# Layer 0's slot table in a two-layer attention and mixture-of-experts kernel: weighted one-hots in one DVE operation per column, half of the lane one-hots on POOL

**Profiler page.** One profiled execution on the slowest core, in us unless ns is written; L12 is line 12 of the kernel. 1 busy time (PEld: TensorE's weight loads), 2 busy tenths in 40 slices (PEclk: granted clock), 3 DMA queues, 4 the chain that ended last, 5 costly groups with the idle time before them and its releaser, 6 DMA issues.

```text
span 980.1 us, 16548 instructions
## 1 busy us (share of the span) xinstructions
PE 798.0 (81%) x5690; PEld 719.8 (73%) x5690; DVE 629.2 (64%) x1064; ACT 500.4 (51%) x830; POOL 344.8 (35%) x337
## 2 busy tenths in 40 slices
PE   4899999725999999999999999971598538787780
PEld 3567676515999999999999999971476438777780
DVE  4765553566776776767767767734797846555663
ACT  1464654212666666666666666640344216565660
POOL 6455655214212213213113122012321165666650
PEclk9999999855999999999999999995599859999995
DMA  4000000006665656656656657315000035666648
GB/s 148 1 1 1 22 1 22 22 21 230 213 213 182 226 193 195 221 194 205 212 193 211 213 181 223 125 54 172 21 22 21 22 107 175 202 208 205 180 140 273
DMA packets 52484, 134.09 MB, mean 137 GB/s; under 512 B 7137, under 2 KB 21858, under 8 KB 52450
## 3 DMA queue, kind: packets, MB, share of 16 engines
q1 hardware_dynamic: 43618, 109.54, 34.2%
q0 software_dynamic: 8832, 24.13, 7.7%
HBM read 115.29 MB, written 18.35 MB: 136 GB/s over the span
## 4 chain that ended last, share of the span: by engine, by line
PE 40%; issue 13%; DVE 13%; ACT 11%; POOL 10%; another core or an unknown queue 8%; DMA 3%; SPq 1%; ACTq 0%; DVEq 0%; POOLq 0%
PE ps L292 37%; ACT w_hi L674 4%; POOL p_lo L580 4%; DVE hf L1315 2%; POOL oha L598 2%; DVE x_a L981 2%; PE ps L1779 1%; DVE w_lo L964 1%; ACT sg L815 1%; DMA h_lo<-y_d 1%; ACT sg L916 1%; POOL a_lo L559 1%; ACT xe_hi L674 1%; ACT xr L900 1%
## 5 line engine op out<-in xcount | busy, mean ns | idle before, releaser
L292 PE MATMUL ps<-xe_hi,w_hi 128*128 128x256 f32 x920 | 264.5, 287 | 5.0 <-issue 2.0
L292 PE MATMUL ps<-xe_lo,w_hi 128*128 128x256 f32 x920 | 261.8, 285 | 0.4 <-issue 0.4
L292 PE MATMUL ps<-xe_hi,w_lo 128*128 128x256 f32 x920 | 261.7, 284 | 0.3 <-issue 0.3
L964 DVE TENSOR_TENSOR w_lo<-wr,w_hi 128x1024 fp32r<-128x1024 f32 (+1 forms) x184 | 211.3, 1161 | 72.9 <-ACT w_hi L674 72.9
L613 POOL DMA_INDIRECT y_d<-ye,sca x92 | 93.5, 1016 | 340.0 <-ACT ye L831 307.0
L674 ACT ACTIVATE w_hi<-wr 128x1024 fp32r<-128x1024 f32 (+1 forms) x184 | 181.1, 997 | 35.4 <-DMA wr<-in_w 19.8
L292 PEld LDWEIGHTS ps<-xe_hi,w_hi 128*128 128x128 f32 x920 | 178.0, 193 | 12.5 <-DVE hf L1315 5.4
L292 PEld LDWEIGHTS ps<-xe_lo,w_hi 128*128 128x128 f32 x920 | 178.1, 194 | 1.7 <-issue 1.6
L292 PEld LDWEIGHTS ps<-xe_hi,w_lo 128*128 128x128 f32 x920 | 177.9, 193 | 0.5 <-issue 0.5
L292 PE MATMUL ps<-w_hi,h_hi 128*128 128x256 f32 x460 | 133.5, 290 | 1.9 <-DVE h_lo L964 1.4
L292 PE MATMUL ps<-w_hi,h_lo 128*128 128x256 f32 x460 | 130.1, 283 | 4.9 <-issue 4.9
(11 more groups left out here) (289 smaller groups left out, 1307.7 us busy)
## 6 DMA issues: line engine op xcount, KB each, us to landing
wr<-in_w SPq DMA_DIRECT2D x138, 512.0 KB, 5.6
wr<-in_w1gu SPq DMA_DIRECT2D x23, 512.0 KB
wr<-y_d SPq DMA_DIRECT2D x12, 512.0 KB, 5.1
wr<-in_w1d SPq DMA_DIRECT2D x23, 256.0 KB
x_all<-in_x SPq DMA_DIRECT2D x4, 512.0 KB, 5.9
xn_d<-x_b SPq DMA_DIRECT2D x4, 512.0 KB, 3.0
xm_d<-x_b SPq DMA_DIRECT2D x4, 512.0 KB, 2.9
out<-x_all SPq DMA_DIRECT2D x4, 512.0 KB, 5.2
```

The costliest lines, as they stand in the source:

```text
L292: return nc.tensor.matmul(out, w, x, start=start, stop=stop, skip_group_check=True)
L964: return v.tensor_tensor(o, a, b, ALU.subtract)
```

**Old kernel.**

- time, median of 3 runs: 985.21 us (982.59 to 987.25)
- the profiled execution's own time: 982.61 us
- its span: 980.1 us
- mean granted TensorE clock: 0.918 of full speed
- PE busy: 798.0 us, 81%
- DVE busy: 629.2 us, 64%
- ACT busy: 500.4 us, 51%
- POOL busy: 344.8 us, 35%

**Computes.**

```python
def _L0_ffn_ref(x, router_w, gate_w, up_w, down_w):
    xf = x.reshape(-1, H)
    probs = jax.nn.softmax(xf @ router_w.T, axis=-1)
    topk_p, topk_i = jax.lax.top_k(probs, 2)
    topk_p = topk_p / topk_p.sum(axis=-1, keepdims=True)
    for e in range(8):
        sel = topk_i == e
        mask, w_tok = sel.any(axis=-1), (topk_p * sel).sum(axis=-1)
        mean_w = w_tok.sum() / max(mask.sum(), 1)
        h = silu(xf @ gate_w[e].T) * (xf @ up_w[e].T)
        out += mask[:, None] * (h @ down_w[e].T) * mean_w
    return out

x = x + _L0_xattn_ref(_layernorm(x), ctx_1024, ctx_1024, ...)
x = x + _L0_ffn_ref(_layernorm(x), ...)
x = x + _L1_xattn_ref(_layernorm(x), ctx_1024, ctx_1024, ...)
x = x + _L1_ffn_ref(_layernorm(x), ...)
```

**Patch.** For layer 0 alone, DVE no longer makes plain row one-hots: for each of the 32 columns (16 tiles, 2 choices) one `tensor_scalar` compares the row numbers with the column's row and multiplies by its token number, and writes `oha`. DVE's lane one-hots cover tiles 0 to 7; POOL, which no longer multiplies, makes those of tiles 8 to 15 with one `tensor_scalar` per column, and counts them on a semaphore of its own. The order on DVE is: rows of tiles 0 to 7, lanes of tiles 0 to 3, lanes of 4 to 7, rows of tiles 8 to 15, then the expert numbers. The stores of the normalised tokens of both layers count on one semaphore, `xn_st`, where layer 1 had `xm_st`.

```diff
@@ POOL
-            weigh_one_hots(0, r0)
+            pool.wait_ge(r0["place"], 1)
+            for t in range(NT // 2, NT):
+                for c in range(2):
+                    ins = g.tensor_scalar(ohb[:, c, t, :], iota_p[:, :], sb_f[:, c, t:t + 1], None, ALU.is_equal)
+                if t % GT == GT - 1:
+                    ins.then_inc(ob_ok, 1)
             pool.wait_ge(r0["tab"], 1)
...
-            pool.wait_ge(xm_st, 16 * NG)
+            pool.wait_ge(xn_st, 32 * NG)
@@ DVE
+            def mark_rows(h, r):
+
+                for t in range(h * NT // 2, (h + 1) * NT // 2):
+                    for c in range(2):
+                        ins = v.tensor_scalar(oha[:, c, t, 0, 0:SH], iota_h[:, 0:SH], sa_f[:, c, t:t + 1],
+                                              tok1[:, c, t:t + 1], ALU.is_equal, ALU.mult)
+                ins.then_inc(r["oha"], 1)
+
+            def mark_lanes(h):
+
+                for c in range(2):
+                    v.tensor_tensor(ohb[:, c, h * GT:(h + 1) * GT, :], b_row(iota_p[:, :], GT),
+                                    b_tile(sb_f[:, c, h * GT:(h + 1) * GT], P), ALU.is_equal).then_inc(r0["ohb"], 1)
@@ DVE, place
-                for h in range(2):
-                    ts = slice(h * NT // 2, (h + 1) * NT // 2)
-                    for c in range(2):
-                        ins = v.tensor_tensor(oh_a[:, c, ts, :], b_row(iota_h[:, :], NT // 2), b_tile(sa_f[:, c, ts], SH),
-                                              ALU.is_equal)
-                    ins.then_inc(r["place"], 1)
+                if n == 0:
+                    dve.sem_inc(r["place"], 1)
+                    mark_rows(0, r)
+                    mark_lanes(0)
+                    mark_lanes(1)
+                    mark_rows(1, r)
+                else:
+                    for h in range(2):
+                        ts = slice(h * NT // 2, (h + 1) * NT // 2)
+                        for c in range(2):
+                            ins = v.tensor_tensor(oh_a[:, c, ts, :], b_row(iota_h[:, :], NT // 2), b_tile(sa_f[:, c, ts], SH),
+                                                  ALU.is_equal)
+                        ins.then_inc(r["place"], 1)
...
                 v.tensor_copy(eid[n][:, :], eid_f[0:1, :]).then_inc(r["eid"], 1)
-                for h in range(NG):
-                    ts = slice(h * GT, (h + 1) * GT)
-                    for c in range(2):
-                        if n == 1:
+                if n == 1:
+                    for h in range(NG):
+                        ts = slice(h * GT, (h + 1) * GT)
+                        for c in range(2):
                             v.tensor_tensor(oha[:, c, ts, 2, :], oh_a[:, c, ts, :], b_tile(s_lo32[:, c, ts], SH), ALU.mult)
-                        v.tensor_tensor(ohb[:, c, ts, :], b_row(iota_p[:, :], GT), b_tile(sb_f[:, c, ts], P),
-                                        ALU.is_equal).then_inc(r["ohb"], 1)
+                            v.tensor_tensor(ohb[:, c, ts, :], b_row(iota_p[:, :], GT), b_tile(sb_f[:, c, ts], P),
+                                            ALU.is_equal).then_inc(r["ohb"], 1)
@@ TensorE, invert
                     if t % GT == 0:
-                        pe.wait_ge(r["ohb"], 2 + 2 * t // GT)
+                        if r is r1 or t < NT // 2:
+                            pe.wait_ge(r["ohb"], 2 + 2 * t // GT)
+                        else:
+                            pe.wait_ge(ob_ok, 1 + (t - NT // 2) // GT)
```

More of the change, by code:

```diff
@@ L261, in build_program @@
         dn_ok, dt_mm, rc_ok, wd_ok, bc_mm, rb_ok, a_ok, a_hs, a_ls = (sem(n) for n in ("dn_ok", "dt_mm", "rc_ok", "wd_ok", "bc_mm", "rb_ok", "a_ok", "a_hs", "a_ls"))
-        cc_mm, x1_ok, xn_st, xm_st = (sem(n) for n in ("cc_mm", "x1_ok", "xn_st", "xm_st"))
+        cc_mm, x1_ok, xn_st, ob_ok = (sem(n) for n in ("cc_mm", "x1_ok", "xn_st", "ob_ok"))
         lg_mm, lg_ok = sem("lg_mm"), sem("lg_ok")
@@ L444, in _ @@
                 sp.wait_ge(nb["xn"], NG + g + 1)
-                sp.dma_start(rows(xm_d, g), nb["x"][:, :, :]).then_inc(xm_st, 16)
+                sp.dma_start(rows(xm_d, g), nb["x"][:, :, :]).then_inc(xn_st, 16)
             sp.wait_ge(x2_ok, NG - 1)
@@ L476, in _ @@
                 sp.dma_start(rows(out_d, g), group(x_all, g)).then_inc(so_st, 16)
-            for s, v in ((so_st, 16 * NG), (xm_st, 16 * NG), (xn_st, 16 * NG)):
+            for s, v in ((so_st, 16 * NG), (xn_st, 32 * NG)):
                 sp.wait_ge(s, v)
@@ L1361, in group1 @@
                     if d:
-                        dve.wait_ge(xm_st, 16 * (g - 1))
+                        dve.wait_ge(xn_st, 16 * (NG + g - 1))
                     normalise(nb, NG + g - 1, tile_of(g - 1))
```

**Effect.** Run time stayed within half a per cent, up by 0.47%.

The change takes 989.59 us where the kernel before takes 985.2 us, medians of 18 runs each: ratio 1.0047, 95% interval 1.0032 to 1.0061. It is slower by 4.4 us. The prediction had 983.7 us, range 980.5 to 986.8. (In the utilisation rows of the page before, the stretch of the change, 196 to 245 us, is the ninth and tenth digit.)

The account below looks back on a forecast made before the run. The prediction took TensorE's wait for layer 0's slot-table one-hots as the bound, with the stage behind limited by TensorE: table 2.5 us earlier, less 1 us for late weights and shared DMA, net -1.5 us, giving 983.7 us, range 980.5 to 986.8.

Parts of the forecast that it names:

- the price of one column: DVE's weighted row one-hots, layer 0: one operation per column, estimated 0.12 us at 46 columns, 1.9 us for 16.
- The table 2.5 us earlier: Layer 0's slot table, where TensorE waits for the one-hots: both matmul halves end near 226.3, table about 2.5 us earlier.
- Expert numbers near 223.4: On DVE, the numbers releasing the weight loads are written after all one-hots, near 223.4 and not 219.71.
- ACT's copies ending just when the tokens come: ScalarE's weight copies end near 236.1 instead of 232.44, just when the gathered rows would be wanted.
- 1 us for the late weights: Before the first expert tile: later weight loads, with gathers sharing the DMA engines with the weight burst, lose 1 us.
- 16 lane operations at 0.3 us each: POOL's lane one-hots: 4.8 us plus some 3 us of being held up, ending near 224.
- strongest way to the other side: DVE holds POOL up through nearly all 16 operations, table no earlier, weights 3.7 us late: 988 us; no separate chance given.
- Within 0.5%: Whole kernel: time within 0.5% of the kernel before, chance 0.88; faster by over 0.5% 0.06, slower 0.06.

Follow-up runs that it names:

- the second profile of the change: The change itself, unaltered, run and traced once more beside the other follow-up kernels on their chip, against the kernel before: ratio 1.0037 (1.0021 to 1.0053).

**Why the prediction was wrong.**

Distances below are counted from DVE's first maximum over layer 0's router logits.

**The main cause.** The kernel takes 4.4 us more (ratio 1.0047, interval 1.0032 to 1.0061) because the expert numbers, which release the weight loads, are written behind all the one-hots, and these take far longer than forecast: the 32 single-column operations on DVE cost 8.9 us in all (4.35 + 4.55). So the first weight load goes out 8.2 us later (228.89 against 220.71; 8.1 when both are counted from the first maximum). Late loads alone are enough for such a loss: with them delayed by 7.7 us in the kernel before, and the table where it was, the first expert matmul came 4.9 us later and the ratio was 1.0035. And more than half of the loss goes with them: in the change with the expert numbers ahead of the one-hots 2.2 to 2.7 us came back up to the first expert matmul, and the ratio was 1.0013 (0.9997 to 1.0028).

**How the 4.2 us up to the first expert matmul add up.** The slot table is read 1.8 us later (27.0 against 25.2). The gathered tokens take 7.7 and not 6.7 us from the first gather to the transposes, as their DMAs run beside the weights': 1.0. From the transposes to the first matmul it takes 3.9 and not 2.5 us, as ACT is still at its weight copies: 1.4. So in this trace the late table is worth 1.8 and the late weights 2.4. The two are not independent: with early weights the late table costs 2.1, and with a table 1.5 us early, weights 5.6 us late leave a loss of 2.9.

**The step that failed: the price of one column.** I put a DVE operation with two per-partition scalars and 46 columns at 0.12 us, from one with 256 columns at no more than 0.345, and so 16 at 1.9 us. It costs 0.214 with POOL idle and 0.27 to 0.28 beside POOL's operations. The forecast thus took off 0.225 us for 210 columns and left some 0.07 whatever the size. In the trace the four with 256 columns start one each 0.32 us (four in 1.38 us, each 0.41 long), and those with 46 one each 0.214 us. So, if the two forms are alike but for their size, 210 columns are worth 0.11 us and about 0.19 us are there whatever the size. The Trainium skill has such a rule in "VectorE: DVE Perf Modes", section "The TRN2 errata — SBUF-src ops pay a fixed extra latency per instruction": a fixed cost per instruction, which weighs the more the smaller the operand. The trace agrees with the rule but not with its size: by the page's formula, 58 cycles at 0.96 GHz plus one cycle or half a one per element, I estimate 0.08 to 0.11 us for 46 columns, and the measured 0.214 decides. Two batched comparisons and two batched multiplications make the rows of eight tiles in 1.9 us (215.89 to 217.82 in that trace) where 16 single operations need 3.4 (215.81 to 219.24): that was measured with all lane one-hots on DVE and everything else the same, and it brought 1.0 us up to the first expert matmul.

**What followed from it.** Three forecasts hung on that price. The table 2.5 us earlier: it came 1.8 later; with batched rows and all lane one-hots on DVE it did come 1.5 earlier. Expert numbers near 223.4: they came at 227.72. And ACT's copies ending just when the tokens come: they ended after them, and ACT took up the tokens at 242.94, 1.5 us after the transposes were done (240.36 + 1.11).

**The second step that failed: 1 us for the late weights.** That the numbers move behind the one-hots, that the weights come late, and that gathers and weights then share the DMA engines was in the prediction, for 1 us in all; in the change they are worth 2.4. The forecast had -2.5 for the table and +1 for the weights, the trace has +1.8 and +2.4: 4.3 of the 5.7 us between them lie in the table and 1.4 in the weights. The forecast moved ACT's copies with the loads, 3.7 us for both. In the change the first load is 8.1 us later and the end of the sixth copy 10.5 (39.1 against 28.6), as the loads take longer when the gathers run beside them. Cheap rows alone do not save the forecast: with batched rows and all lane one-hots on DVE the loads were 5.6 us late, the table 1.5 us early, and the kernel still 1.0025 (1.0011 to 1.0039) slower. What a table 2.5 us early with loads 3.7 us late would give, as forecast, was not run.

**POOL.** I had its 16 lane operations at 0.3 us each, with 3 us of being held up, ending near 224. They take 0.6 us each and end at 227.8. One of them held through all of DVE's four operations on two tensors: in the trace of the change, POOL's busy time and instructions in the stretch of those four read

```profile
220.16:222.56 2.40, 2.40 (x1) 0.50 0.00 0
```

that is, one operation, busy for the whole 2.40 us. This fits what the Trainium skill says in "GPSIMD Engine Reference", section "Key points": the engine shares its SBUF interfaces with VectorE, and DVE operations with two SBUF inputs contend with it. POOL was not what made the change slow: with all lane one-hots on DVE the ratio was 1.0042. The prediction's strongest way to the other side had POOL as the one that is last, and 988 us; it was DVE. But POOL's price was wrong enough to matter as soon as the rows are cheap: with the rows batched and POOL's half kept TensorE waits for POOL last, the table is read as late as in the change (26.9), and the ratio is 1.0038.

**The chances.** Within 0.5% had 0.88, and the measured ratio of 1.0047 is just inside; that is luck, for the direction and the terms for the table and for the weights were both wrong and the time lies 2.8 us above the range.

What stays open: how much of the 0.19 us is due to the two scalars being read per partition. In the trace of the change two DVE operations on 46 columns with immediate scalars (constants in the instruction) start 0.10 us apart (231.11 and 231.21), which points to the scalars; no run isolated it.

**What to carry to other kernels.**

Before batched operations are split into one per column, take the time between two starts of the smallest such operation in the trace, not a larger one scaled down: 16 small ones at 0.21 us lost against four of 0.48 us. When work moves on an engine, list everything that the engine writes behind it: here a step of 0.8 us released 3 MB of loads (six of 512 KB), and moving it ahead of the one-hots brought back half of the loss or more. Where two paths lead into the same point (indices to tokens, numbers to weights), time both: here a table 1.5 us earlier gained nothing while the weights slipped by 5.6.

**What the runs showed of the hardware that was not expected.**

- A DVE operation with two per-partition scalars on 128x46 starts each 0.214 us, and on 128x256 each 0.32 us; two with immediates on 128x46 start 0.10 us apart.
- POOL and DVE on SBUF at the same time can slow one another also where both have one tensor input. In the change DVE's columns go from 3.52 us per 16 to 4.35 and 4.55, while 15 of POOL's 16 operations take 0.595 us, no more than the 0.6 us of those that run when DVE is through. With the expert numbers ahead of the one-hots the same columns took 3.62 and 3.51 us, while POOL's operations took 0.66 us in the median. What decides which of the two is slowed was not isolated.
- The gathers' median time from issue to landing (six gathers) went from 3.8 us, with the burst of weight loads nearly over, to 6.0 us beside it, and 4.8 in the second profile of the change. The burst takes longer as well: from the first load to the end of ACT's sixth weight copy 11.7 us before, 14.1 and 14.7 in the two profiles of the change.
